# Mixture of experts on one core: hidden features computed with the expert's weights as the stationary operand

## The chip, the core and the metric

The kernel runs on one core of a Trainium2 chip. A core has TensorE (matmuls, with a second row PEld for its weight loads), VectorE (DVE in the profile), ScalarE (ACT), GpSimd (POOL) and SyncE (SP), which issues most DMAs. The metric is the time of one execution on the device in microseconds; the smaller the better. The median of three runs of the kernel before is 845.29 us (844.01 to 848.28).

## What is computed

Four layers, each added to its input: a graph layer, a mixture of experts, a second graph layer, a small integer layer. The change touches the mixture of experts. 1536 tokens of 512 features choose two of eight experts; each expert has 256 inner features:

```python
logits = xf @ router_w
gate_vals, idx = jax.lax.top_k(logits, K)          # K = 2
gates = jax.nn.softmax(gate_vals, axis=-1)
for e in range(E):                                 # E = 8, D = 512, F = 256
    h = jax.nn.relu(xf @ w1[e] + b1[e]) @ w2[e] + b2[e]
    y = _layernorm(xf + h, gamma[e], beta[e])
    w = jnp.sum(jnp.where(idx == e, gates, 0.0), axis=-1)
    out = out + w[:, None] * y
```

## The kernel before

The kernel is written engine by engine: each engine has its own instruction stream, in an order written out by hand, and semaphores hold the streams together. `then_inc` raises a semaphore when an instruction is done, `wait_ge` holds the stream of an engine.

For the experts the tokens are sorted by expert into 31 chunks (`NCH`) of 128 slots, so that each chunk belongs to one expert. Which one is known only at run time: `chunk_e` holds the numbers, and each engine that needs one reads it into a register (`value_load`) and addresses the expert's weights or rows with it. All weights lie in SBUF: `w1_sb` (8 experts, 4 blocks of 128 input features, 256 columns), `w2_sb`, and the rows of `b1`, `b2` and gamma, each spread over all 128 partitions by a DMA.

One chunk j goes through these steps; buffers and PSUM banks come in pairs, b = j % 2:

- GpSimd gathers the 128 token rows by an indirect DMA (L513, `gather`), adds the row of `b2` to them into `xb` (L534) and later multiplies the normalised result by gamma (L520, `scale`). SyncE stores that (L458).
- TensorE turns the tokens, `turn_tokens` (L860, four transposes into bank 4 + b), and ScalarE copies them to `xsT` (`tokens_out`; the copy is the helper `evac`, L988).
- TensorE computes the inner features, `hidden` (L872): the turned tokens are the stationary operand, `w1` streams past in 256 columns, four matmuls that the trace shows as eight, because an f32 matmul is two instructions. The result has tokens on partitions, in bank b.
- VectorE adds the row of `b1`, `hidden_bias` (L1530), into `hb`. It reads the expert's number for this (L1526).
- TensorE turns the sum, `turn_hidden` (L881, two transposes into bank 6 + b), and ScalarE applies relu on the way to `hbT` (`hidden_out`, L1100).
- TensorE multiplies with `w2`, `expert_out` (L890, four matmul instructions of 512 columns into bank 2 + b).
- VectorE, `residual`: adds `xb` (L1536), takes statistics (L1538, L1541) and adds epsilon (L1543). ScalarE takes the square root (`root`, L1105). VectorE, `scaled`: reciprocal (L1548), one Newton step (L1550 to L1555), and the normalised rows (L1559).

The order per chunk is, on TensorE (`expert_step`): `hidden(j)`, `turn_tokens(j+1)`, `expert_out(j-1)`, `turn_hidden(j)`; on ScalarE (`step`): `tokens_out(j+1)`, `hidden_out(j)`, `root(j-1)`; on VectorE: `hidden_bias(j+1)`, `scaled(j-1)`, `residual(j)`. TensorE's loop turns every four chunks, ScalarE's and VectorE's every two.

Ahead of the loop `gate_beta` puts the gate-weighted beta rows of twelve token blocks into the PSUM banks of `BETA_BANKS`, from where VectorE (`shifted`, L1520) adds them to `x_sb`. Before that, ScalarE copies the turned gates (`gate_T`).

Of the kernel before, what the change touches and what calls it, by code (L numbers as in the profile page):

```python
# [5 lines left out]
ALU = mybir.AluOpType  # L6
ACT = mybir.ActivationFunctionType
# [9 lines left out]
P = 128  # L17
# [7 lines left out]
def gnn_moe_kernel(nc, x, src, dst, img, wf, bf, wi, bi, wa, ba, wn, bn, wim, bim, wap, bap,  # L25
                   router, w1, b1, w2, b2, ffn_gamma, ffn_beta,
                   w_self, w_neigh, l1_bias, l1_gamma, l1_beta, out, xf_dram, y_dram):
    N, D = x.shape
    NB = N // P
    DC = D // P  # L30
# [6 lines left out]
    NE, F = w1.shape[0], w1.shape[2]  # L37
    FC = F // P
    NCH = (N * TOPK + NE * (P - 1)) // P
# [5 lines left out]
    AHEAD = 2  # L45
    BETA_BANKS = (5, 6, 1, 2, 7, 3, 1, 2, 7, 3, 7, 3)
    GC = 4
# [13 lines left out]
    with ExitStack() as ctx:  # L61
        def sb(name, shape, dt=F32):
            return ctx.enter_context(nc.sbuf_tensor(name, shape, dt))

        def sem(name):
            return ctx.enter_context(nc.semaphore(name))
# [26 lines left out]
        def at(start, size):  # L93
            return arena[:, start:start + size]
# [17 lines left out]
        w2_cut = NB * D // (FC * D)  # L112
        b1_row = at(AH + NE * FC * D, NE * F)
        b2_row = at(AH + NE * FC * D + NE * F, NE * D)
# [6 lines left out]
        assert 9 * D + NB * P <= NB * D and NB * D + DC * D <= NE * DC * F  # L121
        assert AH + NE * FC * D + NE * F + 2 * NE * D <= AN + NB * D

# [35 lines left out]
        xsT = work[:, 2048:3072].rearrange("p (b c n) -> p b c n", b=2, c=DC)  # L159
        hb = work[:, 3072:3072 + 2 * F].rearrange("p (b f) -> p b f", b=2)  # L160
        hbT = work[:, 3584:3584 + 2 * F].rearrange("p (b c n) -> p b c n", b=2, c=FC)
# [79 lines left out]
        gate_r = work_r[:, 4096 + N:4096 + N + NB * 4 * NE].rearrange("p (b k e) -> p b k e", b=NB, k=4)  # L241

        beta_sb = sb("beta_sb", [4 * NE, D])
        beta_r = sb("beta_r", [4 * NE, D], F32R)
# [117 lines left out]
        xs_ps = sem("xs_ps")  # L362
        xs_T = sem("xs_T")
        hid_ps = sem("hid_ps")
        hid_sb = sem("hid_sb")
        hidT_ps = sem("hidT_ps")
        hidT_sb = sem("hidT_sb")
# [33 lines left out]
        def _(sp):  # L401
# [47 lines left out]
            sp.dma_start(w2v[:, w2_cut:NE], w2d[:, w2_cut:NE]).then_inc(w2_in, 16)  # L449
            sp.dma_start(b1_row, b1.partition_broadcast(P)).then_inc(ffn_rows_in, 16)  # L450
            sp.wait_ge(xf_out, 16 * len(GROUPS))
# [109 lines left out]
        def _(pe):  # L561
# [288 lines left out]
            gate_beta(0, 6)  # L850
            pe.wait_ge(w1_in, 48)
            pe.wait_ge(w2_in, 32)
# [10 lines left out]
            def expert_of(j):  # L863
                return pe.value_load(chunk_e[0:1, bass.ds(j, 1)], min_val=0, max_val=NE - 1)

            def hidden(j, b, free):
                e = expert_of(j)
                pe.wait_ge(xs_T, j + 1)
                if free is not None:
                    pe.wait_ge(hid_sb, free)  # L870
                for k in range(DC):
                    last = mm(ps[:, b, 0:F], xsT[:, b, k, :], w1_sb[:, bass.ds(e * (DC * F) + k * F, F)],  # L872
                              start=(k == 0), stop=(k == DC - 1))
                last.then_inc(hid_ps, 1)

            def turn_hidden(j, b, free):
                pe.wait_ge(hid_sb, j + 1)
                if free is not None:
                    pe.wait_ge(hidT_sb, free)
                for c in range(FC):  # L880
                    last = nc.tensor.transpose(ps[:, 6 + b, c * P:(c + 1) * P], hb[:, b, c * P:(c + 1) * P], ident[:])  # L881
                last.then_inc(hidT_ps, 1)

# [11 lines left out]
            def expert_step(n, u, turns, more=True):  # L895

                hidden(n + u, u % 2, n + (u - 1))
                if more:
                    turn_tokens(n + (u + 1), u + 1, turns, n + u)
                expert_out(n + (u - 1), 1 - u % 2, n + (u - 2) if u > 1 else None)  # L900
                turn_hidden(n + u, u % 2, n + (u - 1))

            turn_tokens(0, 0, 0, None)
            hidden(0, 0, None)
            gate_beta(6, 10)
            pe.wait_ge(beta_read, 2)
            turn_tokens(1, 1, 0, None)
            turn_hidden(0, 0, None)
            gate_beta(10, NB)
            pe.wait_ge(beta_read, 8)  # L910
            hidden(1, 1, None)
            turn_tokens(2, 2, 0, 1)
            expert_out(0, 0, None)
            pe.wait_ge(beta_read, NB)
            turn_hidden(1, 1, None)
            expert_step(0, 2, 0)
# [69 lines left out]
        def _(act):  # L986
# [109 lines left out]
            def hidden_out(j, b, free):  # L1096
                act.wait_ge(hidT_ps, j + 1)
                if free is not None:
                    act.wait_ge(y_ps, free)
                nc.scalar.activation(hbT[:, b], ps[:, 6 + b, 0:F].rearrange("p (c n) -> p c n", c=FC),  # L1100
                                     ACT.Relu).then_inc(hidT_sb, 1)

# [3 lines left out]

            def step(n, u, more=True):
                if more:
                    tokens_out(n + (u + 1), 1 - u % 2, n + u)
                hidden_out(n + u, u % 2, n + (u - 1))  # L1110
                root(n + (u - 1), 1 - u % 2)

            act.wait_ge(slot_ps, 1)
            for j in range(NJ):
# [3 lines left out]

            tokens_out(0, 0, None)
            tokens_out(1, 1, None)  # L1120
            hidden_out(0, 0, None)
            step(0, 1)
            step(0, 2)
            with act.Fori(0, (NCH - 5) // 2) as i:
                step(2 * i, 3)
                step(2 * i, 4)
            step(NCH - 5, 3)
            step(NCH - 5, 4, more=False)
            root(NCH - 1, 0)
# [56 lines left out]
        def _(dve):  # L1186
# [337 lines left out]

            def hidden_bias(j, b, free):
                e = dve.value_load(chunk_e[0:1, bass.ds(j, 1)], min_val=0, max_val=NE - 1)  # L1526
                dve.wait_ge(hid_ps, j + 1)
                if free is not None:
                    dve.wait_ge(hidT_ps, free)
                v.tensor_tensor(hb[:, b, :], ps[:, b, 0:F], b1_row[:, bass.ds(e * F, F)], ALU.add).then_inc(hid_sb, 1)  # L1530

            def residual(j, b):
# [28 lines left out]

            dve.wait_ge(ffn_rows_in, 48)
            hidden_bias(0, 0, None)
            shifted(6, NB)
            hidden_bias(1, 1, None)
            residual(0, 0)

            hidden_bias(2, 0, 1)
            scaled(0, 0, None)
            residual(1, 1)  # L1570
            hidden_bias(3, 1, 2)
            scaled(1, 1, None)
            residual(2, 0)
            with dve.Fori(0, (NCH - 5) // 2) as i:
                for u in range(2):
                    hidden_bias(2 * i + (4 + u), u, 2 * i + (3 + u))
                    scaled(2 * i + (2 + u), u, i + 1)
                    residual(2 * i + (3 + u), 1 - u)
            hidden_bias(NCH - 1, 0, NCH - 2)
            scaled(NCH - 3, 0, (NCH - 3) // 2)  # L1580
# [196 lines left out]
```

## Time and profile before

| | us |
|---|---|
| median of three runs | 845.29 |
| profiled execution | 844.49 |
| its span, first to last instruction | 842.6 |
| TensorE busy | 712.2 |
| VectorE busy | 494.0 |
| ScalarE busy | 275.7 |
| GpSimd busy | 166.9 |

The rows in the section below come from this one profiled execution. The expert stage lies between 477 and 630 us of it. A row of the view in order of time gives start, duration, engine, line of the kernel, operation, tiles written and read, shape and count, and in brackets how long the engine had been idle before and which instruction ended that; "issue" means that the trace shows nothing the engine waited for. Instructions that stand close together on one line are merged into one row with a count. The engines' own register instructions are not counted as busy; their rows carry the engine's name with a q.

### The profile page before, as it was taken

Reading aid. Unit: us, or ns where it says so; the run is one execution under the profiler, and the core shown is the slowest. Engines: PE = TensorE matmul, PEld = TensorE weight load, DVE = VectorE, ACT = ScalarE, POOL = GpSimd, SP = SyncE. Lnnn points to the kernel's source line nnn. Section 1 sums busy time; section 2 is a strip of 40 time slices with the busy share of each in tenths; the row PEclk is TensorE's granted clock in tenths of the full one; section 3 lists DMA queues with packets and bytes.
Section 4 is the critical chain, followed back from the end, with each engine's and each line's share of the span. In section 5 each row is a group of like instructions: output and inputs, shape, how many; then the busy total and the mean of one; then the engine's idle time right before and its main releaser. Section 6 shows DMA issues by size and latency. Waiting matters only on the chain.

```text
span 842.6 us, 10769 instructions
## 1 busy us (share of the span) xinstructions
PE 712.2 (85%) x3124; PEld 409.0 (49%) x3125; DVE 494.0 (59%) x1290; ACT 275.7 (33%) x363; POOL 166.9 (20%) x151
## 2 busy tenths in 40 slices
PE   3898888888989999999995699999962999999910
PEld 2532333233447778444555466666631446667700
DVE  5239999998521111053345657767765851677797
ACT  4459888851230110111012132222211441333210
POOL 5000000000000000000000347777756400121220
PEclk9999999999998999999995589999985999999965
DMA  9500000000020000400109713334335600000102
GB/s 318 199 0 2 1 1 1 1 1 2 1 75 25 2 1 1 150 1 37 39 37 371 277 51 124 112 113 124 112 113 171 228 1 1 1 1 1 51 0 100
DMA packets 29645, 59.97 MB, mean 71 GB/s; under 512 B 3392, under 2 KB 9408, under 8 KB 29216
## 3 DMA queue, kind: packets, MB, share of 16 engines
q1 hardware_dynamic: 25200, 44.94, 14.7%
q0 software_dynamic: 4400, 14.42, 5.9%
q8 instruction: 29, 0.48, 0.2%
q14 instruction: 16, 0.13, 0.0%
HBM read 44.93 MB, written 14.42 MB: 70 GB/s over the span
## 4 chain that ended last, share of the span: by engine, by line
PE 64%; DVE 13%; issue 11%; DVEq 7%; DMA 3%; ACT 2%; POOLq 0%; SPq 0%
PE ps L799 10%; PE ps L872 6%; DVEq L1277 5%; PE ps L695 5%; PE ps L933 5%; PE ps L947 5%; PE ps L890 5%; PE ps L767 4%; PE ps L768 4%; PE ps L965 4%; PE ps L964 4%; DVE counts L1281 3%; PE ps L603 3%; PE ps L571 2%; DVE arena L1271 2%
## 5 line engine op out<-in xcount | busy, mean ns | idle before, releaser
L1030 ACT ACTIVATE arena<-arena,img_bias 128x1536 f32<-128x1536 f32 x72 | 111.2, 1573 | 17.3 <-PE ps L630 16.1
L513 POOL DMA_INDIRECT work<-tokens_dram,tok x24 | 23.8, 991 | 469.1 <-DVE tok L1515 460.9
L799 PE MATMUL ps<-arena 128*128 128x512 f32 x192 | 85.5, 604 | 1.2 <-ACT arena L1073 0.8
L642 PE MATMUL ps<-arena 128*128 128x288 bf16 x384 | 65.0, 291 | 18.3 <-DVE counts L1281 16.7
L872 PE MATMUL ps<-arena,work 128*128 x248 | 64.6, 406 | 6.6 <-issue 5.1
L642 PEld LDWEIGHTS ps<-arena 128*128 128x128 bf16 x384 | 30.3, 97 | 79.0 <-DVE arena L1271 39.9
L571 PE MATMUL ps<-ident,arena 128*128 128x128 f32 x192 | 30.5, 300 | 40.9 <-issue 22.6
L1271 DVE TENSOR_TENSOR arena<-arena,win 128x2304 bf16<-128x2304 int16 x48 | 64.9, 1352 | 0.0
L630 PE MATMUL ps<-arena,work 128*32 128x384 f32 x576 | 61.4, 498 | 0.3 <-DVE loose L1299 0.3
L964 PE MATMUL ps<-rows_hi,work_r 128*128 128x512 f32 x144 | 60.6, 421 | 0.0
L767 PE MATMUL ps<-work_r,rows_hi 128*128 128x512 f32 x144 | 59.2, 411 | 0.7 <-ACT work L988 0.7
L799 PEld LDWEIGHTS ps<-arena 128*128 128x128 f32 x192 | 36.7, 194 | 46.2 <-issue 44.1
L890 PE MATMUL ps<-arena,work 128*128 x124 | 58.5, 594 | 0.6 <-ACT work L1100 0.6
L768 PE MATMUL ps<-work_r,rows_lo 128*128 128x512 f32 x144 | 58.3, 405 | 0.0
L965 PE MATMUL ps<-rows_lo,work_r 128*128 128x512 f32 x144 | 56.2, 390 | 0.0
L1403 DVE CAST work_r<-counts 128x512 fp32r<-128x512 uint16 x36 | 15.2, 427 | 68.9 <-PE ps L769 68.9
L872 PEld LDWEIGHTS ps<-arena,work 128*128 128x128 f32 x248 | 46.9, 199 | 17.9 <-issue 12.2
L988 ACT ACTIVATE arena<-ps 128x512 f32<-128x512 f32 (+1 forms) x44 | 24.8, 589 | 81.2 <-PE ps L571 54.0
L571 PEld LDWEIGHTS ps<-ident,arena 128*128 128x128 f32 x192 | 24.5, 154 | 53.6 <-issue 34.3
L1281 DVE TENSOR_TENSOR counts<-counts,ps 128x288 f32 x96 | 43.5, 453 | 7.6 <-DVE counts L1281 1.5
L933 PE MATMUL ps<-arena 128*128 128x512 f32 x96 | 43.8, 601 | 0.0
L695 PE MATMUL ps<-arena 128*128 128x512 f32 x96 | 43.4, 612 | 0.0
(244 smaller groups left out, 1124.6 us busy)
## 6 DMA issues: line engine op xcount, KB each, us to landing
expert_rows_dram<-work SPq DMA_DIRECT2D x31, 256.0 KB, 2.0
arena<-in_x_dram SPq DMA_DIRECT2D x6, 1024.0 KB, 7.7
arena<-in_w_dram SPq DMA_DIRECT2D x1, 3072.0 KB, 17.2
tokens_dram<-arena SPq DMA_DIRECT2D x3, 768.0 KB, 3.5
arena<-in_wim_dram SPq DMA_DIRECT2D x1, 2048.0 KB, 14.5
arena<-in_wap_dram SPq DMA_DIRECT2D x1, 2048.0 KB, 14.7
arena<-in_w_dram SPq DMA_DIRECT2D x1, 2048.0 KB, 8.4
arena<-in_b_dram SPq DMA_DIRECT2D x1, 2048.0 KB, 10.0
```

What stands on the lines that cost most here:

```text
L642: last = mm(ps[:, 2 + (q // GC) % 4, 0:WW], oh_lo[pair % 4][:, a, :, c], oh_win[pair % 4][:, a, :, c], start=(q % GC == 0), stop=(q % GC = ...
L695: last = mm(ps[:, 2 + t % 4, :], wn_sb[:, k, m * P:(m + 1) * P], xT[:, k, j * 512:(j + 1) * 512], start=(k == 0), stop=(k == DC - 1))
L767: mm(bank, rows_hi[:, s, m * P:(m + 1) * P], cf[:, n % 3, :], start=(s == 0), stop=False)
L768: mm(bank, rows_lo[0][:, s, m * P:(m + 1) * P], cf[:, n % 3, :], start=False, stop=False)
L799: last = mm(ps[:, b % 4, :], rows, wap_sb[:, k, :], start=(k == 0), stop=(k == 2 * DC - 1))
L872: last = mm(ps[:, b, 0:F], xsT[:, b, k, :], w1_sb[:, bass.ds(e * (DC * F) + k * F, F)], start=(k == 0), stop=(k == DC - 1))
L890: last = mm(ps[:, 2 + b, :], hbT[:, b, k, :], w2_sb[:, bass.ds(e * (FC * D) + k * D, D)], start=(k == 0), stop=(k == FC - 1))
L933: last = mm(ps[:, b % 4, :], xT[:, k, b * P:(b + 1) * P], wg_sb[:, k, :], start=(k == 0), stop=(k == DC - 1))
L964: mm(ps[:, d % 4, :], cfb[d % 2][:, s, :], rows_hi[:, s, :], start=(s == 0), stop=False)
L965: last = mm(ps[:, d % 4, :], cfb[d % 2][:, s, :], rows_lo[1][:, s, :], start=False, stop=(s == NB - 1))
L1030: nc.scalar.activation(tanh_t[u][:, m, :], node_proj[:, m, :], ACT.Tanh, bias=img_bias[:, m, bass.ds(r, 1)]).then_inc(tanh_sb, 1)
L1271: last = v.tensor_tensor(to, num_win[:, :, 0:n, :].to_broadcast([P, GC, n, 2]), pairs.unsqueeze(2).to_broadcast([P, GC, n, 2]), ALU.is_equal)
```

## The change

`hidden` exchanges its operands: the expert's weights are now stationary and the turned tokens stream past, so that the inner features come out on partitions. The stationary operand needs a fixed place, so ScalarE copies the expert's `w1` (1024 columns) into one of two buffers `w1_now` (`take_w1`), two chunks ahead; it reads the expert's number for this. Each half of the inner features is a separate group of matmuls: eight matmuls of 128 columns per chunk, sixteen instructions in the trace. The bias is now a column per expert and half (`b1_col`, 128 x 16, loaded by a small DMA instead of the spread row), and ScalarE adds it within the relu: two ACTIVATEs of 128 columns per chunk, for which it reads the expert's number too. `hidden_bias` on VectorE, `turn_hidden` on TensorE, `hb`, the spread row and the banks 6 and 7 of the turned features fall away; `gate_beta` uses banks 6 and 7 for the last six blocks, and goes elsewhere between the first chunks. ScalarE's order becomes `hidden_out(j)`, `tokens_out(j+1)`, `take_w1(j+2)`, `root(j-1)`.

```diff
-    BETA_BANKS = (5, 6, 1, 2, 7, 3, 1, 2, 7, 3, 7, 3)
+    BETA_BANKS = (5, 6, 1, 2, 7, 3, 6, 7, 6, 7, 6, 7)
-        b1_row = at(AH + NE * FC * D, NE * F)
+        w1_now = [at(AH + NE * FC * D + k * DC * F, DC * F) for k in range(2)]
+        b1_col = sb("b1_col", [P, NE * FC])
...
-            sp.dma_start(b1_row, b1.partition_broadcast(P)).then_inc(ffn_rows_in, 16)
+            sp.dma_start(b1_col[:], b1).then_inc(ffn_rows_in, 16)
...
-            pe.wait_ge(w1_in, 48)
...
             def hidden(j, b, free):
-                e = expert_of(j)
+                pe.wait_ge(w1_taken, j + 1)
                 pe.wait_ge(xs_T, j + 1)
-                if free is not None:
-                    pe.wait_ge(hid_sb, free)
-                for k in range(DC):
-                    last = mm(ps[:, b, 0:F], xsT[:, b, k, :], w1_sb[:, bass.ds(e * (DC * F) + k * F, F)],
-                              start=(k == 0), stop=(k == DC - 1))
-                last.then_inc(hid_ps, 1)
-
-            def turn_hidden(j, b, free):
-                pe.wait_ge(hid_sb, j + 1)
                 if free is not None:
                     pe.wait_ge(hidT_sb, free)
                 for c in range(FC):
-                    last = nc.tensor.transpose(ps[:, 6 + b, c * P:(c + 1) * P], hb[:, b, c * P:(c + 1) * P], ident[:])
-                last.then_inc(hidT_ps, 1)
+                    for k in range(DC):
+                        last = mm(ps[:, b, c * P:(c + 1) * P], w1_now[b][:, k * F + c * P:k * F + (c + 1) * P],
+                                  xsT[:, b, k, :], start=(k == 0), stop=(k == DC - 1))
+                last.then_inc(hid_ps, 1)
...
                 expert_out(n + (u - 1), 1 - u % 2, n + (u - 2) if u > 1 else None)
-                turn_hidden(n + u, u % 2, n + (u - 1))
 
             turn_tokens(0, 0, 0, None)
             hidden(0, 0, None)
-            gate_beta(6, 10)
-            pe.wait_ge(beta_read, 2)
+            gate_beta(6, 8)
+            pe.wait_ge(beta_read, 1)
             turn_tokens(1, 1, 0, None)
-            turn_hidden(0, 0, None)
+            gate_beta(8, 10)
+            hidden(1, 1, None)
             gate_beta(10, NB)
-            pe.wait_ge(beta_read, 8)
-            hidden(1, 1, None)
             turn_tokens(2, 2, 0, 1)
             expert_out(0, 0, None)
-            pe.wait_ge(beta_read, NB)
-            turn_hidden(1, 1, None)
             expert_step(0, 2, 0)
...
             def hidden_out(j, b, free):
-                act.wait_ge(hidT_ps, j + 1)
+                e = act.value_load(chunk_e[0:1, bass.ds(j, 1)], min_val=0, max_val=NE - 1)
+                act.wait_ge(hid_ps, j + 1)
                 if free is not None:
                     act.wait_ge(y_ps, free)
-                nc.scalar.activation(hbT[:, b], ps[:, 6 + b, 0:F].rearrange("p (c n) -> p c n", c=FC),
-                                     ACT.Relu).then_inc(hidT_sb, 1)
+                for c in range(FC):
+                    last = nc.scalar.activation(hbT[:, b, c, :], ps[:, b, c * P:(c + 1) * P], ACT.Relu,
+                                                bias=b1_col[:, bass.ds(e * FC + c, 1)])
+                last.then_inc(hidT_sb, 1)
...
-            def step(n, u, more=True):
-                if more:
+            def take_w1(j, b, free):
+                e = act.value_load(chunk_e[0:1, bass.ds(j, 1)], min_val=0, max_val=NE - 1)
+                if free is not None:
+                    act.wait_ge(hid_ps, free)
+                evac(w1_now[b], w1_sb[:, bass.ds(e * (DC * F), DC * F)]).then_inc(w1_taken, 1)
+
+            def step(n, u, more=2):
+                hidden_out(n + u, u % 2, n + (u - 1))
+                if more > 0:
                     tokens_out(n + (u + 1), 1 - u % 2, n + u)
-                hidden_out(n + u, u % 2, n + (u - 1))
+                if more > 1:
+                    take_w1(n + (u + 2), u % 2, n + (u + 1))
                 root(n + (u - 1), 1 - u % 2)
 
+            act.wait_ge(tok_ready, 1)
+            act.wait_ge(w1_in, 48)
+            for j in range(2):
+                take_w1(j, j, None)
             act.wait_ge(slot_ps, 1)
...
             tokens_out(0, 0, None)
+            act.wait_ge(ffn_rows_in, 48)
+            hidden_out(0, 0, None)
             tokens_out(1, 1, None)
-            hidden_out(0, 0, None)
-            step(0, 1)
+            take_w1(2, 0, 1)
+            hidden_out(1, 1, None)
+            tokens_out(2, 0, 1)
+            take_w1(3, 1, 2)
+            root(0, 0)
             step(0, 2)
...
-            def hidden_bias(j, b, free):
-                e = dve.value_load(chunk_e[0:1, bass.ds(j, 1)], min_val=0, max_val=NE - 1)
-                dve.wait_ge(hid_ps, j + 1)
-                if free is not None:
-                    dve.wait_ge(hidT_ps, free)
-                v.tensor_tensor(hb[:, b, :], ps[:, b, 0:F], b1_row[:, bass.ds(e * F, F)], ALU.add).then_inc(hid_sb, 1)
...
             with dve.Fori(0, (NCH - 5) // 2) as i:
                 for u in range(2):
-                    hidden_bias(2 * i + (4 + u), u, 2 * i + (3 + u))
                     scaled(2 * i + (2 + u), u, i + 1)
                     residual(2 * i + (3 + u), 1 - u)
```

## Rows read from the trace of the kernel before

**Rows 1.** Chain that ended last, one step: start us, us, what.

```profile
569.66 1.99 PE ps L872 x8
571.64 0.44 PE ps L860 x4
572.08 1.72 PE ps L890 x4
573.80 0.22 PE ps L881 x2
574.02 1.73 PE ps L872 x8
```

**Rows 2.** VectorE in order of time: start us, us, engine, line, instruction, [idle before].

```profile
596.76 0.68 DVE L1536 TENSOR_TENSOR work<-ps,work 128x512 f32<-128x512 f32 x1
...
598.43 0.15 DVE L1543 TENSOR_SCALAR e_mv<-e_mv 128x1 f32<-128x1 f32 x1
599.44 0.42 DVE L1530 TENSOR_TENSOR work<-ps,arena 128x256 f32<-128x256 f32 x1 [0.86 <-PE ps L872]
...
601.07 0.68 DVE L1536 TENSOR_TENSOR work<-ps,work 128x512 f32<-128x512 f32 x1
...
602.74 0.15 DVE L1543 TENSOR_SCALAR e_mv<-e_mv 128x1 f32<-128x1 f32 x1
604.05 0.42 DVE L1530 TENSOR_TENSOR work<-ps,arena 128x256 f32<-128x256 f32 x1 [1.16 <-issue]
...
605.79 0.68 DVE L1536 TENSOR_TENSOR work<-ps,work 128x512 f32<-128x512 f32 x1
```

**Rows 3.** Line 1526, VectorE's register read: count, ns min/median/max, first and last start.

```profile
L1526 DVEq TENSOR_LOAD <-chunk_e x31: 299/306/323, 476.5 to 621.0; - x31
```

**Rows 4.** Chain that ended last, the last step of VectorE.

```profile
623.43 0.69 DVE work L1536
...
625.28 0.21 ACT e_mv L1105
...
626.82 0.69 DVE work L1536
```

**Rows 5.** Busy us (and instructions) of each engine, PEclk, DMA share, GB/s, by stretch.

```profile
core 0: us, PE busy (x) PEld busy (x) DVE busy (x) ACT busy (x) POOL busy (x), PEclk, DMA share, GB/s
478.00:490.00 12.00, 11.81 (x28) 8.07 (x29) 5.21 (x9) 0.90 (x3) 4.02 (x4) 0.50 0.23 71
492.81:626.82 134.01, 126.16 (x524) 83.33 (x522) 96.23 (x330) 35.60 (x89) 97.23 (x83) 1.00 0.34 107
```

**Rows 6.** Chain that ended last, the router's matmuls of 8 columns.

```profile
443.36 2.58 PE ps L788 x24
```

**Rows 7.** Groups of ScalarE by line and shape: count | busy us, mean ns | idle before.

```profile
L988 ACT ACTIVATE arena<-ps 128x512 f32<-128x512 f32 x42 | 23.9, 594 | 71.6 <-PE ps L571 54.0 <-PE ps L603 17.4
L988 ACT ACTIVATE work_r<-counts 128x1536 fp32r<-128x1536 uint16 x12 | 17.7, 1478 | 29.6 <-PE ps L965 29.6
L1048 ACT ACTIVATE arena<-ps,bn_sb 128x512 f32<-128x512 f32 x12 | 8.2, 687 | 39.0 <-PE ps L695 39.0
```

**Rows 8.** ScalarE in order of time, two neighbours and a loop turn.

```profile
441.99 1.09 ACT L988 ACTIVATE arena<-ps 128x512 f32<-128x512 f32 x2 [16.93 <-PE ps L571]
...
544.64 0.60 ACT L988 ACTIVATE work<-ps 128x512 f32<-128x512 f32 x1 [0.28 <-PE ps L860]
```

**Rows 9.** TensorE, VectorE and ScalarE in order of time, first chunks.

```profile
477.43 0.60 ACT L988 ACTIVATE work<-ps 128x512 f32<-128x512 f32 x1 [2.67 <-PE ps L860]
...
478.19 3.78 PE L872 MATMUL ps<-arena,work 128*128 x8 [0.79 <-ACT work L988]
...
490.88 1.88 PE L890 MATMUL ps<-arena,work 128*128 x4
...
492.81 0.69 DVE L1536 TENSOR_TENSOR work<-ps,work 128x512 f32<-128x512 f32 x1 [1.91 <-PE ps L890]
```

**Rows 10.** ScalarE in order of time, ahead of the gate turns.

```profile
472.71 0.59 ACT L988 ACTIVATE work_r<-ps 32x512 fp32r<-32x512 f32 x1 [15.17 <-PE ps L571]
```

**Rows 11.** GpSimd in order of time, its addition of the token rows.

```profile
547.49 1.26 POOL L534 TENSOR_TENSOR work<-work,arena 128x512 f32<-128x512 f32 x1 [0.67 <-DVE work L1536]
```

More of the change, by code:

```diff
@@ L121, in gnn_moe_kernel @@
         assert 9 * D + NB * P <= NB * D and NB * D + DC * D <= NE * DC * F
-        assert AH + NE * FC * D + NE * F + 2 * NE * D <= AN + NB * D
+        assert 2 * DC * F == NE * F and AH + NE * FC * D + NE * F + 2 * NE * D <= AN + NB * D
         counts = sb("counts", [P, NB, N], U16)
@@ L159, in gnn_moe_kernel @@
         xsT = work[:, 2048:3072].rearrange("p (b c n) -> p b c n", b=2, c=DC)
-        hb = work[:, 3072:3072 + 2 * F].rearrange("p (b f) -> p b f", b=2)
         hbT = work[:, 3584:3584 + 2 * F].rearrange("p (b c n) -> p b c n", b=2, c=FC)
@@ L363, in gnn_moe_kernel @@
         xs_T = sem("xs_T")
+        w1_taken = sem("w1_taken")
         hid_ps = sem("hid_ps")
-        hid_sb = sem("hid_sb")
-        hidT_ps = sem("hidT_ps")
         hidT_sb = sem("hidT_sb")
@@ L1126, in _ @@
                 step(2 * i, 4)
-            step(NCH - 5, 3)
-            step(NCH - 5, 4, more=False)
+            step(NCH - 5, 3, more=1)
+            step(NCH - 5, 4, more=0)
             root(NCH - 1, 0)
@@ L1560, in scaled @@
                                 ALU.subtract, ALU.mult).then_inc(yu_ready, 1)
-            dve.wait_ge(ffn_rows_in, 48)
-            hidden_bias(0, 0, None)
             shifted(6, NB)
-            hidden_bias(1, 1, None)
             residual(0, 0)
-            hidden_bias(2, 0, 1)
             scaled(0, 0, None)
             residual(1, 1)
-            hidden_bias(3, 1, 2)
             scaled(1, 1, None)
@@ L1575, in _ @@
                 for u in range(2):
-                    hidden_bias(2 * i + (4 + u), u, 2 * i + (3 + u))
                     scaled(2 * i + (2 + u), u, i + 1)
                     residual(2 * i + (3 + u), 1 - u)
-            hidden_bias(NCH - 1, 0, NCH - 2)
             scaled(NCH - 3, 0, (NCH - 3) // 2)
@@ L1755 @@
         'wap': g['L0_gnn_Wap'], 'bap': g['L0_gnn_bap'],
-        'router': g['L0_ffn_router_w'], 'w1': g['L0_ffn_w1'], 'b1': g['L0_ffn_b1'].reshape(-1),
+        'router': g['L0_ffn_router_w'], 'w1': g['L0_ffn_w1'], 'b1': cols(g['L0_ffn_b1']),
         'w2': g['L0_ffn_w2'], 'b2': g['L0_ffn_b2'].reshape(-1),
```

## The prediction

> **What bounds the kernel now.** I read the chain of work that ended last first. In the expert stage up to 592 us it is TensorE's, and it shows one step as eight matmuls of `hidden` (1.73 or 1.99 us), four token turns (0.44), four of `expert_out` (1.72) and two turns of the hidden features (0.22): 4.1 to 4.4 us [rows 1]. That would make TensorE the bound. But VectorE must then have slack, and the second view, VectorE in order of time, shows none. The sum with the residual (L1536, "the add" below) marks a step: one comes 4.31 us after the last, the next 4.72 us, alternately [rows 2]. Inside, VectorE waits for data only in name: from the last statistics instruction (L1543) to the bias add (L1530) pass 1.01 us where no loop turn lies between and 1.31 us where one does, with 0.85 to 1.16 us of it idle [rows 2]. The trace has the reason: the bias add needs the expert's number in a register, and reading it takes 0.31 us [rows 3] with further register work around it, begun only when L1543 is under way. At the very end the same engine does a step without a bias add, and it takes 3.39 us (623.43 to 626.82) [rows 4]. So VectorE's instruction stream sets the pace, with TensorE close behind. From the first add to the last, 30 steps take 134.01 us at full clock [rows 5]; without the last one, 29 steps at 4.504 us, and (4.31 + 4.72)/2 = 4.515 accounts for that.
>
> **The change, part by part.**
>
> *VectorE loses `hidden_bias`* (one instruction and one register read per chunk). Its step becomes the 3.39 us of the tail, in which ScalarE's square root (0.21 us) is waited for openly [rows 4]. VectorE stops being the pacer.
>
> *TensorE loses the two hidden turns* (0.22 us) and the register work of `hidden` (its operands have fixed places now). In place of eight matmuls of 256 columns come sixteen of 128, each with its own 128x128 f32 weight load. No f32 matmul of 128 columns with such a load stands in this trace; the nearest rows: the router's, with the same load and 8 columns, come 2.58/24 = 0.1075 us apart [rows 6], which bounds the load; the token turns, 128 columns and a load each, 0.44/4 = 0.11 us apart; and 256 columns take 1.73/8 = 0.216, 512 columns 1.72/4 = 0.43 us [rows 1], twice as long for twice the columns with a load under each, so loads cost nothing beside columns. I take 0.11: 16 x 0.11 = 1.76 us, as much as before. Lower bound 0.1075, upper bound load and columns one after the other, 0.215 (3.44 us). After a wait the first load isn't covered: eight took 1.99 us instead of 1.73 [rows 1]; part of that was register work that goes, and I take 0.1 us of it. TensorE's own step is then 1.76 + 0.44 + 1.72 + 0.1 = 4.02 us.
> The token turns show 0.11 us per 128 columns with a full-array load each. Against the change speaks a rule of the Trainium skill, "TensorE: Matmul & The Clock Gate", section "Part 3: Packing small matmuls — row/col tiling": weight loads overlap matmuls in flight only where the row groups differ. By it the sixteen would take the upper bound, which is rival 3 below.
>
> *ScalarE gets more.* Bias and relu are now two ACTIVATEs of 128 columns with a bias column. From 512 columns (594 ns) and 1536 (1478 ns) a column costs 0.86 ns, so 128 take 0.26 us; the bias column adds 687 - 594 = 0.09; that is 0.36 us each. Two ACTIVATEs of 594 ns took 1.09 us, so neighbours overlap by 0.10 [rows 7, 8]. The pair and the token copy behind it take 0.26 + 0.26 + 0.59 = 1.11 us. The copy of 1024 weights is 0.26 + 896 x 0.00086 = 1.03 us per chunk, 31 of them. Both steps read the expert's number into a register, which ScalarE does nowhere in this trace. Lower bound: from the root to the next token copy across a loop turn, without such a read, 0.48 us (the root's 0.20 and an idle 0.28) [rows 8]; upper bound, VectorE's 1.31 us for just this sequence (read, two waits, address) across a loop turn. I take VectorE's two values, 1.0 and 1.3 us: same work, and no row shows a cheaper way to it.
>
> *What is late next.* The order on ScalarE is the point: `hidden_out(j)`, `tokens_out(j+1)`, `take_w1(j+2)`, `root(j-1)`. The root waits for VectorE's statistics, and behind it queue the register read, `hidden_out` and the token copy for which TensorE's next `hidden` waits. Before, the token copy came directly behind the root and the read lay on VectorE. This closes a loop over two chunks: sixteen matmuls 1.76 + 0.1 for the first load; turns 0.44; `expert_out` to the start of the add 1.93 (490.88 to 492.81); the add to the root 1.85 (623.43 to 625.28) [rows 4, 9]; root to first relu 1.0; relu pair and token copy 1.11; to TensorE 0.16 (478.03 to 478.19) [rows 9]. Sum 8.35 us per two steps, or 8.65 with a loop turn. ScalarE's loop holds two steps, so one of the two interleaved chains meets the turn on every lap and sets both: 8.65/2 = 4.33 us per step, above TensorE's 4.02 and VectorE's 3.39.
>
> *What hides.* The weight copies: `take_w1`'s read runs while the token copy runs, the copy ends some 1.5 us behind the token copy (0.4 of read left over, 1.03), and the next root is due 4.33 - 1.0 - 1.11 = 2.2 us behind it: 0.7 us of slack; each us beyond it would lengthen every step by half. A copied weight is used two steps later, so `hidden`'s new wait for it ends early; so does the one for the relus of the chunk before the last; queued behind both on TensorE are the token turns and `expert_out`. The first two copies run while ScalarE idles for 15.17 us ahead of the gate turns [rows 10]; without that cover they would cost about 4 us once. On the DMA queue 1 MB of broadcast bias gives way to 8 KB; the broadcasts behind it land earlier, and nobody waits for them last, so I put it at nothing, and its loss at nothing. In the start (clock at half, 0.50 [rows 5]) `gate_beta` goes to banks 6 and 7 and past the second token turn; VectorE's six adds still follow it, TensorE loses two turns: a gain under half a us, or a loss of the same if a bank wait lands badly; zero. GpSimd waits 0.67 us in a step of 4.31 for VectorE's add [rows 11], so its own floor is 3.64 us, below 4.33. At the tail VectorE's 3.39 us separate the last two adds as before.
>
> *Sum.* 29 x 4.33 + 3.39 = 128.96 us against 134.01: 5.05 us less. The profiled execution took 844.49 us (span 842.6, 1.9 around it): 839.4. The median of the runs lies 0.8 above it: 840.2 us.
>
> **The rivals.**
>
> 1 (forecast). The loop through ScalarE's queue, 4.2 to 4.45 us per step: 29 x 4.2 gives 836.4, 29 x 4.45 gives 843.7. For it: every link has a row, and the same arithmetic yields VectorE's present pace.
>
> 2. ScalarE's register work is cheap, or begins while the root waits, near the lower bound. Then the loop falls below TensorE's 4.02 us, and TensorE binds: 29 x 4.02 + 3.39 = 120.0, 14 us less, 831.3. Against it: on VectorE the read began only with the instruction before it under way.
>
> 3. Weight loads and columns don't overlap at 128 columns: `hidden` 3.44 us, TensorE's step 3.44 + 0.44 + 1.72 = 5.6 us, 29 x 5.6 + 3.39 = 165.8, 32 us more: 877. Slower from 0.14 us per matmul on, where TensorE's step passes 4.5. Against it: the turns at 0.11 us.
>
> 4. Slower by one mechanism: ScalarE's register reads cost twice VectorE's (2.0 and 2.3 us), in front of `hidden_out`. The loop is 9.65 us, 4.83 a step, 143.3 in all: 9.3 us more, 854.6. It decides from 9.01 us on, 0.36 us above my value. For it: ScalarE reads no register from memory anywhere in this trace.
>
> 5. The change doesn't do what it says, because the pace of the stage is held by something that it leaves alone (GpSimd's 3.64 us with its own reads, stores, or the add itself): 4.4 to 4.55 a step, 842 to 847.
>
> **How the numbers follow.** Chances: 0.48, 0.20, 0.06, 0.12, 0.14. A measurement of this kernel can tell about 0.5% (4.2 us) from no change, so "faster" begins below 841.1. Of rival 1 that holds for some three fifths (0.30), all of rival 2 and a little of 5: 0.53. Same: the rest of 1 and most of 5, 0.27. Slower: 3, 4 and a rest of 5, 0.20. The range goes from just under rival 2's 831.3, 830, to the lower part of rival 4, 851; left out are 3, over half of 4 and a few hundredths below.
>
> **What would show it.** In the changed kernel's profile: adds about 4.33 us apart; no register read on VectorE's side and an open wait for the square root; sixteen matmuls in about 1.8 us; from the root to the first relu 1.0 and 1.3 us; TensorE idle some 0.3 us per step ahead of `hidden`, released by ScalarE's token copy; ScalarE's busy time up from 35.6 us [rows 5] by about 39 us (31 x 1.03 for the copies, 0.24 more for each pair of relus). I am wrong if TensorE runs without gaps (rival 2), if the sixteen take over 2.5 us (3), or if root to relu passes 1.7 us (4).

## The result, and the profile of the changed kernel

| | kernel before | changed kernel |
|---|---|---|
| median of the runs beside each other | 844.65 us (843.74 to 848.28, 4 runs) | 834.85 us (832.68 to 837.55, 4 runs) |
| ratio, 95% interval | | 0.9878 (0.9829 to 0.9926) |
| profiled execution, span | 844.49, 842.6 us | 837.55, 835.8 us |
| first token turn to first add | 16.09 us | 12.81 us |
| first add to last add, 30 steps | 134.01 us | 128.06 us |
| ScalarE busy in those steps | 35.60 us | 65.19 us |

The kernel became 1.2% faster. The forecast was 840.2 us with a range of 830 to 851, and 128.96 us for the thirty steps. The steps gained 5.95 us for the 5.05 forecast; the medians differ by 9.8, nearly twice that.

Of the 6.9 us between the two profiled executions, 5.95 are the thirty steps and 3.28 lie between the first token turn and the first add. Against them stands 2.18 us, because the first token turn itself came later (478.90 for 476.72 us) after work that the change leaves alone. Over all executions traced here that turn starts anywhere between 472.6 and 484.3 us, so a single execution's total says little of a step. Below, the time from the first add to the last is what is compared, and medians where several runs were made.

The steps first, by stretch, as in [rows 5] (busy us and instructions of each engine, PEclk, DMA share, GB/s):

```profile
core 0: us, PE busy (x) PEld busy (x) DVE busy (x) ACT busy (x) POOL busy (x), PEclk, DMA share, GB/s
478.00:490.00 12.00, 11.12 (x54) 8.37 (x53) 5.94 (x11) 3.51 (x8) 4.99 (x5) 0.74 0.32 88
491.71:619.77 128.06, 120.11 (x696) 84.13 (x694) 110.63 (x300) 65.19 (x145) 97.86 (x83) 1.00 0.35 111
```

VectorE lost an instruction of 0.42 us in every step, and yet its busy time went up, from 96.23 us [rows 5] to 110.63: something on VectorE became longer. The next view is VectorE in order of time, one step (start us, us, engine, line, instruction, [idle before]), which answers [rows 2]:

```profile
543.14 0.68 DVE L1536 TENSOR_TENSOR work<-ps,work 128x512 f32<-128x512 f32 x1
543.86 0.69 DVE L1538 BATCH_NORM_STATS2 e_stats<-work 128x6 f32<-128x512 f32 x1
...
544.81 0.15 DVE L1543 TENSOR_SCALAR e_mv<-e_mv 128x1 f32<-128x1 f32 x1
545.23 0.16 DVE L1548 RECIPROCAL e_mv<-e_mv 128x1 f32<-128x1 f32 x1 [0.27 <-ACT e_mv L1095]
545.43 1.09 DVE L1550 SCALAR_TENSOR_TENSOR e_mv<-e_mv 128x1 f32<-128x1 f32 x1
546.56 0.15 DVE L1553 TENSOR_SCALAR e_mv<-e_mv 128x1 f32<-128x1 f32 x1
546.75 0.16 DVE L1555 TENSOR_TENSOR e_mv<-e_mv 128x1 f32<-128x1 f32 x1
547.04 0.55 DVE L1559 TENSOR_SCALAR work<-work,e_mv 128x512 f32<-128x512 f32 x1
547.50 0.68 DVE L1536 TENSOR_TENSOR work<-ps,work 128x512 f32<-128x512 f32 x1
```

The adds (L1536) are 4.36 us apart here and 4.26 in the next step, alternately, 4.31 on average; the first step (3.94) and the last (3.39) are shorter. The register read is gone and the root is waited for openly (0.27 us), both as foreseen. What nobody foresaw is L1550, one step of the root's refinement on a single column: 1.09 us. All 31 of them, the changed kernel first, then the kernel before (ns min/median/max, first and last start):

```profile
L1550 DVE SCALAR_TENSOR_TENSOR e_mv<-e_mv x31: 219/1092/1102, 494.0 to 622.1; 128x1 f32<-128x1 f32 x31
```

```profile
L1550 DVE SCALAR_TENSOR_TENSOR e_mv<-e_mv x31: 219/220/356, 495.9 to 629.1; 128x1 f32<-128x1 f32 x31
```

The same instruction took 0.22 us before. Twenty-eight of the 31 now take 1.08 to 1.10 us; the first and the last two take 0.22. GpSimd has nothing under way beside those three; beside the others it has, as its rows in order of time show for the same stretch:

```profile
544.01 1.27 POOL L533 TENSOR_TENSOR work<-work,arena 128x512 f32<-128x512 f32 x1 [0.63 <-DVE work L1536]
545.24 1.27 POOL L519 TENSOR_TENSOR work<-work,arena 128x512 f32<-128x512 f32 x1
546.65 1.05 POOL L512 DMA_INDIRECT work<-tokens_dram,tok  x1
548.38 1.28 POOL L533 TENSOR_TENSOR work<-row_bias,arena 128x512 f32<-128x512 f32 x1 [0.67 <-DVE work L1536]
549.61 1.26 POOL L519 TENSOR_TENSOR work<-work,arena 128x512 f32<-128x512 f32 x1
```

GpSimd's multiplication by gamma (L519) ends at 545.24 + 1.27 = 546.51, and L1550, begun at 545.43, ends at 546.52. All 28 long ones end 0.01 to 0.02 us behind GpSimd's multiplication. No semaphore joins the two, and the chain of work that ended last books the time as VectorE's own (start us, us, what):

```profile
545.00 0.21 ACT e_mv L1095
545.21 0.02 issue
545.23 0.17 DVE e_mv L1548
545.41 0.02 issue
545.43 1.10 DVE e_mv L1550
546.53 0.02 issue
546.56 0.17 DVE e_mv L1553
```

L1550 reads two tensors from SBUF, and so do GpSimd's two instructions. The Trainium skill, "SBUF — State Buffer", section "Who interferes with whom", says that a VectorE instruction with two SBUF inputs contends with a GpSimd instruction that reads SBUF, that such a contention is an exclusive lock, and that the order of issue decides who blocks. The trace agrees: 1.09 us where L519 is under way, 0.22 where GpSimd is idle. L1555 reads two tensors as well, but beside GpSimd's indirect DMA (L512) or nothing, and takes 0.16 us in all 31 chunks.

That gives a loop of its own: an add; 0.87 us later GpSimd's L533, which waits for that add; L533 and L519, 2.50 us; L1550 let go 0.01 us behind them; then L1553 to L1559 and the next add, 0.98 or 0.88. Together 4.36 or 4.26 us, which is the step.

ScalarE and TensorE, same stretch, to compare with [rows 1, 8]:

```profile
545.00 0.20 ACT L1095 ACTIVATE e_mv<-e_mv 128x1 f32<-128x1 f32 x1 [1.08 <-DVE e_mv L1543]
545.79 0.62 ACT L1089 ACTIVATE work<-ps,b_col 128x128 f32<-128x128 f32 x2 [0.59 <-issue]
546.30 0.60 ACT L975 ACTIVATE work<-ps 128x512 f32<-128x512 f32 x1
546.81 1.06 ACT L975 ACTIVATE arena<-arena 128x1024 f32 x1
549.36 0.20 ACT L1095 ACTIVATE e_mv<-e_mv 128x1 f32<-128x1 f32 x1 [1.49 <-DVE e_mv L1543]
550.47 0.62 ACT L1089 ACTIVATE work<-ps,b_col 128x128 f32<-128x128 f32 x2 [0.91 <-issue]
```

```profile
543.06 2.02 PE L871 MATMUL ps<-work,arena 128*128 128x128 f32 x16 [0.49 <-issue]
544.92 0.60 PE L858 MATMUL ps<-ident,row_bias 128*128 128x128 f32 x4
545.36 1.88 PE L881 MATMUL ps<-arena,work 128*128 x4
```

From the root to the first relu pass 0.79 us, or 1.11 across the loop turn. TensorE idles ahead of `hidden` in every second step, 0.49 us here and 0.34 two steps later, until the token copy lands. Sixteen products take 544.92 - 543.06 = 1.86 us after that wait, and 1.78 (0.1115 each) without one, as the row of e3_both below has it.

### The profile page after: what moved, and what is told of

It reads as the page before. It is cut to its first block, busy times and chain, and to the rows that moved or that the text cites. A ratio compares the mean times of both kernels' runs of the same rounds, so it can differ in the third digit from the quotient of the medians.

```text
span 835.8 us, 11093 instructions
## 1 busy us (share of the span) xinstructions
PE 704.9 (84%) x3310; PEld 409.8 (49%) x3311; DVE 507.5 (61%) x1259; ACT 310.5 (37%) x426; POOL 168.0 (20%) x151
## 4 chain that ended last, share of the span: by engine, by line
PE 55%; DVE 24%; issue 10%; DVEq 7%; ACT 3%; DMA 1%
PE ps L798 10%; DVEq L1284 5%; PE ps L920 5%; PE ps L694 5%; PE ps L934 5%; PE ps L766 4%; PE ps L767 4%; PE ps L952 4%; DVE e_mv L1550 4%; PE ps L951 4%; PE ps L602 3%; DVE counts L1288 3%; PE ps L570 3%; DVE work L1536 2%; DVE e_stats L1538 2%
## 5 line engine op out<-in xcount | busy, mean ns | idle before, releaser
L512 POOL DMA_INDIRECT work<-tokens_dram,tok x24 | 24.5, 1020 | 469.8 <-DVE tok L1522 461.9
L871 PEld LDWEIGHTS ps<-work,arena 128*128 128x128 f32 x496 | 59.5, 196 | 27.5 <-issue 23.0
L871 PE MATMUL ps<-work,arena 128*128 128x128 f32 x496 | 63.9, 283 | 6.4 <-issue 5.6
L881 PE MATMUL ps<-arena,work 128*128 x124 | 58.4, 594 | 0.0
L766 PE MATMUL ps<-work_r,rows_hi 128*128 128x512 f32 x144 | 57.5, 400 | 0.7 <-ACT work L975 0.7
```

Source lines behind the costliest of these rows:

```text
L766: mm(bank, rows_hi[:, s, m * P:(m + 1) * P], cf[:, n % 3, :], start=(s == 0), stop=False)
L871: last = mm(ps[:, b, c * P:(c + 1) * P], w1_now[b][:, k * F + c * P:k * F + (c + 1) * P], xsT[:, b, k, :], start=(k == 0), stop=(k == DC - 1))
```

## The experiments

What these rows suggest: two loops lie within 0.1 us of each other. The VectorE and GpSimd loop just described gives 4.31 us. ScalarE's loop, the forecast, comes to 8.14 or 8.46 us per two steps with the links as they turned out (the sum in e1's expectation below), 4.23 a step. TensorE's 3.94 lies under both. The rivals: that ScalarE's loop paces after all, and that L1550's 1.09 us is mere waiting that costs nothing. The differences expected are of the size of the scatter between runs, so the steps of one traced execution of each kernel decide below, and the whole times stand beside them as medians, with ratios to the kernel before from runs beside each other. The steps repeat well: the three kernels that ScalarE's loop paces in the same way (e1, f1, f2) differ by 0.12 us in thirty.

**e1_dve_one_input: L1550 and L1555 with one tensor input.** The second factor goes in as a column of scalars.

```diff
-                v.scalar_tensor_tensor(out=e_mv[:, b, 5:6], in0=e_mv[:, b, 4:5], scalar=e_mv[:, b, 4:5],
-                                       in1=e_mv[:, b, 2:3], op0=ALU.mult, op1=ALU.mult).then_inc(er_ready, 1)
+                v.tensor_scalar(e_mv[:, b, 5:6], e_mv[:, b, 4:5], e_mv[:, b, 4:5], e_mv[:, b, 2:3],
+                                ALU.mult, ALU.mult).then_inc(er_ready, 1)
...
-                v.tensor_tensor(e_mv[:, b, 7:8], e_mv[:, b, 6:7], e_mv[:, b, 4:5], ALU.mult).then_inc(er_ready, 1)
+                v.tensor_scalar(e_mv[:, b, 7:8], e_mv[:, b, 6:7], e_mv[:, b, 4:5], None, ALU.mult).then_inc(er_ready, 1)
```

> The changed kernel, but the two multiplications of 128x1 in the Newton step of `scaled` (L1550, L1555) are written with one tensor input and column scalars in place of two tensor inputs; same numbers. Theory A (in the changed kernel VectorE's L1550 waits each time for the end of GpSimd's instruction, because it reads two tensors from SBUF; 1.09 us beside GpSimd, 0.22 without): L1550 falls to about 0.2 us, VectorE no longer paces, and the loop through ScalarE's queue is next: with the links of the changed kernel's trace (1.86 + 0.44 + 1.72 + 0.20 + 1.86 + 1.11 across a loop turn + 1.11 + 0.16) 8.46 us per two steps, 4.23 a step instead of 4.31, so 2.3 us less, about 832.5. Theory B (L1550 is slow for another reason, such as operands just written by ScalarE): L1550 stays at 1.09 and the time does not move. Theory C (TensorE is what comes next): 4.0 a step, 9 us less, about 826.

835.15 us (828.64 to 836.99, 4 runs), ratio 0.9859 (0.9800 to 0.9919); thirty steps 124.29 us, the steps 3.94 and 4.46 in turn, 8.40 for two. L1550, all 31:

```profile
L1550 DVE TENSOR_SCALAR e_mv<-e_mv x31: 272/273/275, 496.8 to 621.0; 128x1 f32<-128x1 f32 x31
```

The hold is gone in every chunk, and the steps shorten by 0.12 us each and no more: the next loop stands right behind. Its 8.40 us for two steps is what ScalarE's links add up to across a loop turn, 1.86 + 0.44 + 1.92 + 1.86 + 1.11 + 1.11 + 0.10, the last (token copy to TensorE) as measured. The whole time doesn't tell this kernel from the changed one (0.9859 and 0.9878 of the kernel before).

**e2_root_late: ScalarE reads the register ahead of the root, VectorE as in the changed kernel.** The loop is turned so that the read and the loop turn run while the root waits.

```diff
             def step(n, u, more=2):
-                hidden_out(n + u, u % 2, n + (u - 1))
+                e = expert_for(n + u)
+                root(n + (u - 2), u % 2)
+                hidden_out(n + u, u % 2, n + (u - 1), e)
...
-                root(n + (u - 1), 1 - u % 2)
```

> The changed kernel with ScalarE's step rotated: the register read for `hidden_out` and the turn of its loop come ahead of the wait for the root instead of behind it; VectorE untouched. Theory A (VectorE, held by GpSimd, paces at 4.31 us): root to first relu falls from 0.79 and 1.11 us to about 0.2, the token copy comes earlier, TensorE's idle before `hidden` shrinks, and the step stays 4.26 and 4.36 us; time unmoved within 1 us. Forecast's theory (the loop through ScalarE's queue paces): two steps lose 0.6 to 0.9 us, 4.0 a step, 9 us less, about 826.

838.70 us (835.33 to 843.98, 10 runs), ratio 0.9917 (0.9882 to 0.9951); thirty steps 127.91 us, mean step 4.31. ScalarE in order of time: the relus now follow the root at once, where 0.59 and 0.91 us lay between.

```profile
545.29 0.20 ACT L1099 ACTIVATE e_mv<-e_mv 128x1 f32<-128x1 f32 x1 [2.12 <-DVE e_mv L1548]
545.53 0.62 ACT L1093 ACTIVATE work<-ps,b_col 128x128 f32<-128x128 f32 x2
546.05 0.60 ACT L975 ACTIVATE work<-ps 128x512 f32<-128x512 f32 x1
```

The two-tensor step (L1555 in this kernel) still takes a median of 1.09 us. From root to first relu it is now 0.24 and 0.17 us, for 0.79 and 1.11, and the step did not move: in the changed kernel the forecast's loop does not pace.

**e3_both: the two edits together.**

> Both edits: one-input forms on VectorE and the rotated step on ScalarE. Theory A: with both loops shortened TensorE is left, 16 x 0.1115 + 0.44 + 1.72 = 3.94 us plus little, so about 4.0 us a step, 29 x 0.3 = 9 us less than the changed kernel, about 826; more than the sum of the two single edits. If a further bound exists (GpSimd 3.64, stores) it shows between 4.0 and 4.2: 826 to 832.

824.27 us (821.66 to 827.33, 4 runs), ratio 0.9744 (0.9702 to 0.9786). Thirty steps 117.38 us, 3.94 each. The chain that ended last holds TensorE alone:

```profile
543.38 1.78 PE ps L871 x16
545.16 0.44 PE ps L858 x4
545.60 1.72 PE ps L881 x4
547.32 1.78 PE ps L871 x16
```

1.78 + 0.44 + 1.72 = 3.94. Alone the edits bring 3.8 us (e1) and 0.15 (e2) in the thirty steps, both bring 10.7; each alone runs into the other loop. This kernel is the fastest of the case, with the same operand exchange.

**f2_no_gamma: GpSimd's multiplication cut to one column.**

```diff
-                pool.tensor_tensor(yu[:, j % 2, :], yu[:, j % 2, :], gamma_row[:, bass.ds(e * D, D)],
+                pool.tensor_tensor(yu[:, j % 2, 0:1], yu[:, j % 2, 0:1], gamma_row[:, bass.ds(e * D, 1)],
```

> The changed kernel with GpSimd's multiplication by the expert's gamma cut from 512 columns to 1 (the other columns' gamma is left out). Theory: VectorE's two-tensor Newton step (L1550) takes 1.09 us only because GpSimd's multiplication is under way when it comes; without that it takes 0.22 us again in all chunks, VectorE's loop falls to 3.5 us or less, and ScalarE's loop paces at 4.19 us as in e1: thirty steps about 124 us. Rival: the 1.09 us has another cause (the wait on the root, a queue): it stays, and the thirty steps stay at 128 us.

One run, 837.68 us; all columns of gamma but one are left out. Thirty steps 124.18 us, 3.94 and 4.46 in turn. L1550, untouched:

```profile
L1550 DVE SCALAR_TENSOR_TENSOR e_mv<-e_mv x31: 218/220/221, 498.5 to 622.7; 128x1 f32<-128x1 f32 x31
```

With GpSimd's instruction out of the way the unchanged L1550 takes 0.22 us in every chunk, and the steps are those of e1. This edit shortens GpSimd's own step too, but e1 leaves GpSimd alone and gives the same steps. The cause of the 1.09 us is GpSimd's instruction under way, seen from both sides.

**f1_weights_once: e1 with 8 of the 1,024 weight columns copied from the third chunk on.**

```diff
-                evac(w1_now[b], w1_sb[:, bass.ds(e * (DC * F), DC * F)]).then_inc(w1_taken, 1)
+                n = DC * F if free is None else 8
+                evac(w1_now[b][:, 0:n], w1_sb[:, bass.ds(e * (DC * F), n)]).then_inc(w1_taken, 1)
```

> The kernel e1_dve_one_input (VectorE's Newton steps with one-input forms), and ScalarE copies all 1,024 columns of expert weights only for the first two chunks; from the third on it copies 8 columns, so TensorE multiplies stale weights (the weights of later chunks are left out; all waits and instructions stay). In e1 ScalarE's loop paces (8.40 us per two steps). Theory: the weight copy lies in ScalarE's slack ahead of the root (it ends 1.08 and 1.49 us before it), so taking 0.85 us of its 1.06 us away leaves the steps at 4.19 us and the thirty steps at 124.3 us. Rival: ScalarE's work as such paces; then the step falls by up to 0.85 us, until TensorE's 3.94 us holds: thirty steps 117 to 118 us.

One run, 827.55 us; the weights of later chunks are left out, and a copy takes 0.21 us for 1.06. Thirty steps 124.30 us against e1's 124.29. The weight copy, the largest piece of work that the change gives ScalarE, costs nothing even where ScalarE's loop paces.

**f5_read_twice: e1 with a second register read ahead of the relus.**

```diff
             def hidden_out(j, b, free):
+                act.value_load(chunk_e[0:1, bass.ds(j, 1)], min_val=0, max_val=NE - 1)
                 e = act.value_load(chunk_e[0:1, bass.ds(j, 1)], min_val=0, max_val=NE - 1)
```

> The kernel e1_dve_one_input, in which ScalarE's loop paces (4.19 us a step), with the register read ahead of each first relu done twice. One read with its address and check steps takes about 0.5 us of ScalarE's queue here (0.28 us the load itself). Theory: two chunks stand interleaved in ScalarE's loop, so what is put between a root and the next relu pair counts once in two steps: the two-step time goes from 8.40 to about 8.9 us, 4.45 us a step, thirty steps about 131.5 us. Rival 1: the read is covered by the wait for TensorE: 124.3 us as in e1. Rival 2: it counts in every step in full: 4.7 us a step, 139 us.

One run, 843.84 us. Thirty steps 131.84 us, at last 3.94 and 5.00 in turn, 8.94 for two. The added read (ns min/median/max) and ScalarE in order of time:

```profile
L1085 ACTq TENSOR_LOAD <-chunk_e x31: 271/277/284, 483.4 to 621.0; - x31
```

```profile
548.86 0.20 ACT L1096 ACTIVATE e_mv<-e_mv 128x1 f32<-128x1 f32 x1 [0.21 <-DVE e_mv L1544]
550.19 0.62 ACT L1090 ACTIVATE work<-ps,b_col 128x128 f32<-128x128 f32 x2 [1.13 <-PE ps L871]
...
553.87 0.20 ACT L1096 ACTIVATE e_mv<-e_mv 128x1 f32<-128x1 f32 x1 [1.59 <-DVE e_mv L1544]
```

Root to relu is 1.33 us for 0.79, 0.54 more, and two steps are 0.54 longer than e1's 8.40: half of it in each, as the forecast said of this loop. (The row names L871 as what ended the idle time; its sixteen are through at 549.81, and the reads' own work on ScalarE's queue runs on to 550.13.) Taking 0.85 us of work out (f1) does nothing and putting a read of half a us in costs 7.5 us over thirty steps. In this loop place decides, not the amount.

**e4_before_one_input: the kernel before with e1's two forms.** The edit is that of e1.

> The kernel before with the one-input forms on VectorE alone. Theory A: there L1550 took 0.22 us in all steps but one (the bias add pushes it behind the end of GpSimd's instruction), so nothing is gained: 4.31 and 4.72 us a step, time within 1 us of the kernel before (844.65). If the two-input forms cost something by themselves, it is a few tenths of 0.05 us per step, under 2 us.

848.42 us (843.92 to 856.55, 10 runs), ratio 1.0043 (1.0003 to 1.0083); thirty steps 138.09 us for 134.01. There was next to no hold to remove (one chunk), and the one-input forms are 0.05 us longer each (0.273 for 0.220, 0.214 for 0.159) on the engine that paces: most steps are 0.10 to 0.12 us longer (4.41 and 4.84). In seven chunks L1559 also takes 0.77 us for 0.55, and the step is 4.65; why wasn't tested, and with it the loss is larger than expected. The forms pay only where the hold is.

**f3_before_read_ahead: the kernel before with its register read moved.** Operands as before; VectorE reads the expert's number ahead of the add, behind L1559, in place of behind L1543.

```diff
-            residual(2, 0)
             with dve.Fori(0, (NCH - 5) // 2) as i:
                 for u in range(2):
-                    hidden_bias(2 * i + (4 + u), u, 2 * i + (3 + u))
+                    e = expert_for(2 * i + (4 + u))
+                    residual(2 * i + (2 + u), u)
+                    hidden_bias(2 * i + (4 + u), u, 2 * i + (3 + u), e)
                     scaled(2 * i + (2 + u), u, i + 1)
-                    residual(2 * i + (3 + u), 1 - u)
+            residual(NCH - 3, 0)
```

> The kernel before (operands not exchanged, VectorE still adds the bias, TensorE still turns), with the bias add's register read put ahead of the add of b2 on VectorE, where the previous chunk's 0.55 us scaling covers it, in place of behind the variance step, where it costs 1.01 and 1.31 us. Theory: VectorE's own step falls from 4.31/4.72 to 3.6 to 4.0 us, and then the same GpSimd hold as in the changed kernel takes over: L1550 about 1.0 us in most chunks, steps 4.3 to 4.5 us, thirty steps 129 to 134 us, 838 to 845 us; that is, some of the change's gain without any exchange of operands. Rival 1: the read costs the same wherever it stands: no difference, 134 us. Rival 2: TensorE's 4.2 us (16 more half-width products' worth of turns and the wider weight loads) sets the step and L1550 stays at 0.22: 126 to 127 us.

858.40 us (856.21 to 862.18, 4 runs), ratio 1.0122 (1.0061 to 1.0184): slower than before, where a gain or none was expected. Thirty steps 145.20 us, 4.72 and 5.24 in turn. VectorE and GpSimd in order of time:

```profile
553.33 0.69 DVE L1540 TENSOR_TENSOR work<-ps,work 128x512 f32<-128x512 f32 x1 [0.26 <-issue]
...
555.82 0.89 DVE L1554 SCALAR_TENSOR_TENSOR e_mv<-e_mv 128x1 f32<-128x1 f32 x1
...
557.13 0.55 DVE L1563 TENSOR_SCALAR work<-work,e_mv 128x512 f32<-128x512 f32 x1
558.55 0.69 DVE L1540 TENSOR_TENSOR work<-ps,work 128x512 f32<-128x512 f32 x1 [0.87 <-issue]
```

```profile
554.21 1.26 POOL L534 TENSOR_TENSOR work<-work,arena 128x512 f32<-128x512 f32 x1 [1.02 <-DVE work L1540]
555.43 1.27 POOL L520 TENSOR_TENSOR work<-work,arena 128x512 f32<-128x512 f32 x1
```

With the read out of its old place the two-tensor step (L1554 here) came early enough to meet GpSimd's multiplication: it ends at 556.71, GpSimd's at 556.70. The loop is the changed kernel's, with the register read now inside it: 0.88 + 2.49 + 0.01 + 1.84 = 5.22 with the loop turn, and 4.72 without. The theory's mechanism was right and its size wrong: I had counted the read as covered by L1559, but 0.26 and 0.87 us of idle ahead of the add stayed, on the held path.

**f4_before_read_ahead_one_input: f3 with the one-input forms.**

> The kernel before with the register read put ahead as in f3_before_read_ahead, and the one-input forms of e1 as well. Theory: no hold on L1550 (0.27 us), so what paces is the longer of VectorE (3.7 to 4.1 us) and TensorE with its turns (8 x 0.216 + 0.44 + 1.72 + 0.22 + gaps, 4.15 to 4.25 us): thirty steps 125 to 128 us, 835 to 840 us, level with the changed kernel and above e3_both's 117.4 by TensorE's turns and the rest of its longer step. Rival: VectorE is still the pacer with the read's cost moved but not hidden: 132 to 137 us.

839.04 us (834.07 to 841.12, 4 runs), ratio 0.9893 (0.9823 to 0.9963); thirty steps 127.80 us, 4.16 and 4.43 in turn, as expected. Two edits on VectorE, without any exchange of operands, bring the steps to where the change brings them (128.06). How much further they could go without the exchange wasn't run. TensorE's products and turns alone, 1.73 + 0.44 + 1.72 + 0.22 = 4.11 us a step [rows 1], set an estimated floor above e3_both's 3.94.

## Why the prediction came out as it did

**What bounds the kernel now: right.** VectorE paced, for 0.11 us more on it lengthened the steps (e4), and its register read took up its slack [rows 2, 3]; f4 moves that read and uses the one-input forms, without the exchange, and gains 6.2 us in thirty steps.

**"VectorE's step becomes the 3.39 us of the tail": this step failed.** The tail [rows 4] is a step in which GpSimd is idle. In the loop VectorE's step is 3.39 + 0.87 us of hold on L1550 = 4.26, plus 0.10 at the loop turn. The forecast's paragraph on GpSimd looked at its semaphore waits only [rows 11] and set its floor at 3.64 us; the link by which it holds VectorE is in no semaphore. In the kernel before it hardly showed, since the 1.01 or 1.31 us of register work ahead of the bias add [rows 2] delayed L1550 to the end of GpSimd's work: in the step of [rows 2] it starts at 599.97, and GpSimd's multiplication ends 0.17 us later. A single L1550 of 356 ns was the only trace of it. Of the 0.92 and 1.33 us by which VectorE's step could fall (from 4.31 and 4.72 to 3.39), the hold gave back 0.87 in every step. The kernel before in order of time, VectorE and then GpSimd:

```profile
599.97 0.22 DVE L1550 SCALAR_TENSOR_TENSOR e_mv<-e_mv 128x1 f32<-128x1 f32 x1
598.87 1.27 POOL L520 TENSOR_TENSOR work<-work,arena 128x512 f32<-128x512 f32 x1
```

**The forecast itself: the number for the steps held, its pacer did not.** 4.33 us a step was forecast and 4.31 measured, but by the loop through VectorE and GpSimd (e2: ScalarE's links shorter, step unmoved). ScalarE's loop stands just below it at 4.20 us (e1, f2), so the sum was right to 0.9 us in 129 with the pacer wrong. That is partly luck: GpSimd's two instructions are a link of the loop that sets the step, and nothing in the forecast's sum knew of them.

**The terms of ScalarE's loop.** Root to first relu: 0.79 and 1.11 us, for 1.0 and 1.3 taken from VectorE; ScalarE's register load is 0.28 us for VectorE's 0.31, and the work around it is shorter too. Relu pair and token copy 1.11 (545.79 to 546.90), as forecast. Sixteen products 1.78 for 1.76, the first-load allowance 0.08 for 0.1. Add to root 1.86 for 1.85. `expert_out` to the add 1.92 for 1.93, where the add waits for it (e1). Token copy to TensorE 0.10 for 0.16. The loop's sum comes to 8.08 or 8.40 for 8.35 or 8.65, and e1 measured 8.40. That a us put ahead of the relus lengthens each step by half was right (f5). Rival 4, dear register reads on ScalarE (2.0 and 2.3 us), is out: they came 0.2 us cheaper than forecast.

**Weight loads: right.** 0.1115 us a product, for 0.11 taken; rival 3 would have needed 0.14. The rule of the Trainium skill, "TensorE: Matmul & The Clock Gate", section "Part 3: Packing small matmuls — row/col tiling", which stood behind rival 3, does not describe what these f32 products do.

**What hides: right.** The weight copy ends 1.08 and 1.49 us ahead of the root, and 0.76 and 1.59 in e1, where ScalarE's loop paces as the forecast had it, for 0.7 forecast; f1 shows that it costs nothing. The first two copies fill ScalarE's idle time at 466.55 to 468.55 us, and 5.14 us of idle stay behind them. ScalarE's busy time rose by 29.6 us in the thirty steps (65.19 - 35.60); the 28 copies in the stretch, 1.057 us each, are 29.6 by themselves, and the overlaps of neighbours take off as much as the longer relus add (6.7 us). The forecast's 39 us added both up.

**Rival 2** (TensorE at 4.02 us a step) is what e3_both became: 3.94, the 0.1 of the first load being covered too. **Rival 5** had the right suspect, GpSimd, and the wrong mechanism and size.

**The start, put at zero: mis-sized.** From the first token turn to the first add the changed kernel takes 12.81 us for 16.09; in all seven traced kernels with the exchange it is 12.1 to 12.8, in the four without it 14.9 to 16.1. In 478 to 490 us the granted clock was 0.74 for 0.50 [rows 5]; the second chunk's products took 2.05 us, against 3.78 for the eight wider ones before, as the clock was back at its upper level (1.00, 2.4 GHz, from 486 us on) by then. Whether it is the turns that left, the new order of `gate_beta` or the denser stream that brings the clock back sooner wasn't separated. In the profiled execution 2.2 us of it were offset by the later first turn, so that it lies 1.9 us below its forecast of 839.4. The median of the runs lies 5.4 us below the forecast of 840.2, and the other 3.5 come from the last term of the sum: the median was put 0.8 us above the profiled execution, but that one was the slowest of the four and lies 2.7 above their median. That the range held the result is owed to its width as well.

## What to carry to other kernels

Taking an instruction out of an engine's queue moves all that stands behind it earlier, and what it then meets may be held by an engine that it shares no semaphore with. Before trusting a tail step as the price of a loop step, compare what the other engines do beside each of its instructions, and look for two-tensor instructions on VectorE beside GpSimd's. Where two loops lie within some per cent of each other, either fix alone measures as nothing or as little (e2, e1), and only both show what the change was worth (e3_both).

## What the runs showed of the hardware

- A VectorE instruction with two tensor inputs on one column (L1550), 0.22 us by itself, lasts to 0.01 to 0.02 us behind the end of a 1.27 us GpSimd instruction that reads two: 1.09 us in the changed kernel, 0.89 in f3. Written with one tensor input it takes 0.27 us in all 31 chunks, beside GpSimd or not (e1). The chain of waits books the hold as the instruction's own duration.
- A register read costs by its place. On ScalarE one read with its address work adds 0.54 us between a root and the next relu (f5); done ahead of the root, while that waits, it leaves 0.17 to 0.24 us between them (e2). On VectorE a read placed behind a 0.55 us instruction still left 0.26 us of idle, 0.87 with the loop turn (f3).
- f32 products of 128 columns, each with its own 128x128 load, follow each other every 0.1115 us, half the 0.216 of 256 columns: the load is covered.
